# Expert stage: two chunks of an expert as one unit, high and low parts 1024 columns wide

**Trace summary.** The page is one execution under the profiler, slowest core; times in us unless marked ns, Lnnn a source line. Parts: engine busy times, 40 slices in busy tenths (PEclk is TensorE's granted clock), DMA queues, the critical chain, the costliest instruction groups (busy, mean ns, idle before and its releaser), DMA issues.

```text
span 2905.8 us, 98174 instructions
## 1 busy us (share of the span) xinstructions
PE 2719.8 (94%) x29467; PEld 2221.7 (76%) x29467; DVE 2692.9 (93%) x5348; ACT 2526.7 (87%) x6069; POOL 1931.6 (66%) x2168
## 2 busy tenths in 40 slices
PE   0999999999999999999999999999999968978887
PEld 0888888888888888888888888888888847764444
DVE  6999999999999999999999999999999976459998
ACT  0999999999999999999999999999999931129998
POOL 0788878787888888787878888887878730002232
PEclk9999999999999999999999999999999975559999
DMA  6000000000000000000000000000000000000000
GB/s 139 10 10 10 10 10 10 10 9 10 10 10 10 10 10 10 10 10 10 10 10 10 10 10 10 10 10 10 10 10 10 10 2 0 0 0 6 7 7 9
DMA packets 149421, 34.48 MB, mean 12 GB/s; under 512 B 147758, under 2 KB 148270, under 8 KB 148526
## 3 DMA queue, kind: packets, MB, share of 16 engines
q1 hardware_dynamic: 149404, 34.27, 6.2%
HBM read 9.81 MB, written 2.10 MB: 4 GB/s over the span
## 4 chain that ended last, share of the span: by engine, by line
PE 83%; issue 8%; DVE 4%; POOL 3%; DMA 1%; SPq 1%; POOLq 0%; ACT 0%; DVEq 0%; ACTq 0%
PE bank L1054 39%; PE bank L1070 27%; PE bank L1042 11%; POOL xs L480 2%; PE bank L1036 1%; DMA xs<-in_x 1%; PE bank L1160 1%; PE bank L1143 1%; PE bank L1148 1%; PE bank L1153 1%; DVE xs L880 1%; PE bank L1139 1%; POOL xs L487 0%; POOL xs L489 0%; SPq L371 0%
## 5 line engine op out<-in xcount | busy, mean ns | idle before, releaser
L421 POOL TENSOR_TENSOR ptlo<-pt,pthi 128x375 f16<-128x375 f32 x1640 | 1459.3, 902 | 474.4 <-ACT pthi L519 474.3
L1054 PE MATMUL bank<-ablklo,h0hi 125*128 125x150 f16 (+1 forms) x4920 | 1169.1, 238 | 0.0
L1054 PE MATMUL bank<-ablkhi,h0hi 125*128 125x150 f16 (+1 forms) x4920 | 1133.0, 241 | 0.9 <-DVE h0lo L745 0.9
L1054 PE MATMUL bank<-ablkhi,h0lo 125*128 125x150 f16 (+1 forms) x4920 | 1128.7, 239 | 0.0
L745 DVE SCALAR_TENSOR_TENSOR h0lo<-bank,h0hi 125x384 f16<-125x384 f32 x1640 | 905.2, 552 | 45.2 <-ACT h0hi L514 12.6
L519 ACT ACTIVATE pt<-bank 128x375 f32<-128x375 f32 x1640 | 798.3, 487 | 76.2 <-PE bank L1054 3.6
L514 ACT ACTIVATE h0hi<-bank 125x384 f16<-125x384 f32 x1640 | 827.6, 505 | 7.2 <-PE bank L1042 7.0
L519 ACT ACTIVATE pthi<-bank 128x375 f16<-128x375 f32 x1640 | 798.4, 487 | 0.0
L758 DVE SCALAR_TENSOR_TENSOR q<-bank,col,abar 128x375 f32<-128x375 f32 x1230 | 738.1, 600 | 21.3 <-PE bank L1070 0.9
L1042 PEld LDWEIGHTS bank<-w0b,yt 72*128 72x128 f16 x4920 | 400.3, 100 | 232.5 <-DMA yt<-ylo 73.6
L769 DVE TENSOR_REDUCE hbar<-q 128x750 f32 (+1 forms) x615 | 568.0, 924 | 0.2
(11 more groups left out here) (206 smaller groups left out, 2405.7 us busy)
## 6 DMA issues: line engine op xcount, KB each, us to landing
yt<-yhi SPq DMA_DIRECT2D x820, 8.8 KB
yt<-ylo SPq DMA_DIRECT2D x820, 8.8 KB
xs<-in_x SPq DMA_DIRECT2D x10, 720.7 KB, 21.2
xcur<-xs SPq DMA_DIRECT2D x205, 35.2 KB, 2.2
out<-xs SPq DMA_DIRECT2D x16, 128.0 KB, 2.0
ew<-in_ew SPq DMA_DIRECT2D x3, 512.0 KB
bn1row<-in_bn1t SPq DMA_DIRECT2D x1, 320.0 KB, 3.4
bn2row<-in_bn2t SPq DMA_DIRECT2D x1, 160.0 KB, 5.2
```

The costliest lines, as they stand in the source:

```text
L421: pool.tensor_tensor(ptlo[:, s % PBUF, :], pt[:, s % PBUF, :], pthi[:, s % PBUF, :], ALU.subtract)\
L1054: mm = pe.matmul(bank[2 + s % 2][:, c0:c0 + width], h[:, s % HBUF, b * C:(b + 1) * C], a[0:BLOCK, ABASE[b]:ABASE[b] + width], start=first, ...
```

**Old kernel.**

| | before |
|---|---|
| median of 3 runs | 2911.79 us |
| profiled execution | 2907.66 us |
| its span | 2905.8 us |
| busy over the span: PE / VectorE / ScalarE / GpSimd | 94% / 93% / 87% / 66% |
| busy from 2820 to 2860 us (expert stage): PE / VectorE / ScalarE / GpSimd, of 40 us | 33.11 / 37.95 / 39.06 / 11.73 us |
| granted TensorE clock from 2640 to 2860 us | 1.00 |

**Task.**

```python
xf = x.reshape(-1, D)                                   # 8192 x 64, layernormed
gate_logits = xf @ Wg + bg
top_w, top_i = jax.lax.top_k(gate_logits, 2)
top_w = jax.nn.softmax(top_w, axis=-1)
w_dense = jnp.sum(jax.nn.one_hot(top_i, E) * top_w[..., None], axis=1)
out = jnp.zeros_like(xf)
for e in range(E):                                      # E = 8, H = 256, D = 64
    h = jax.nn.gelu(xf @ W1[e] + b1[e], approximate=False)
    out = out + w_dense[:, e:e + 1] * (h @ W2[e] + b2[e])
```

**Change tried.** The two chunks of an expert become one unit in two neighbouring banks (a tile of 1024 columns, `duo`); three such units take turns for the first products, and the fourth holds the second products. First products and GELUs still work on 512 columns each, but the signals between the engines are per unit. A high or low part is one instruction of 1024 columns; ScalarE makes the high part for experts 0, 2, 3, 5 and 7, right behind the unit's two GELUs, and VectorE for experts 1, 4 and 6. First products run two units ahead. Since 8 units don't divide by 3, the loops are unrolled by three quads, with the first three quads and the last outside the loop.

```diff
@@ -84,11 +84,11 @@
 ROUNDS = QUADS // 2
 RTILES = 2 * QUAD
 CHUNKS = 2 * E
-ZBANK = [0, 1, 2, 3, 4, 0, 1, 2, 3, 4, 5, 0, 1, 2, 3, 4]
-SPARE = 6
-BACK = [min(d for d in range(1, CHUNKS + 1) if ZBANK[e - d] == ZBANK[e]) for e in range(CHUNKS)]
-DVE_HIGH = [0, 3, 7, 11, 14]
-ACT_HIGH = [e for e in range(CHUNKS) if e not in DVE_HIGH]
+PAIRS = 3
+TURN = 3
+DVE_HIGH = [1, 4, 6]
+ACT_HIGH = [x for x in range(E) if x not in DVE_HIGH]
+PAIR = 2 * QTOK
 PART = 4
 PARTS = CHUNKS // PART
 XTOP = 2.0 ** 10
@@ -103,7 +103,8 @@
         def sem(name):
             return ctx.enter_context(nc.semaphore(name))
 
-        bank = [ctx.enter_context(nc.psum_tensor(f"bank{n}", [P, 512], F32)) for n in range(8)]
+        duo = [ctx.enter_context(nc.psum_tensor(f"duo{n}", [P, 1024], F32)) for n in range(4)]
+        bank = [duo[n // 2][:, n % 2 * 512:(n % 2 + 1) * 512] for n in range(8)]
 
 
         xs = sb("xs", [P, PADDED * CIN])
@@ -232,8 +233,8 @@
         assert at <= PADDED * CIN
 
         at = attention_at
-        ghi = again(SPARE * QTOK // 2).bitcast(F16)
-        glo = again(SPARE * QTOK // 2).bitcast(F16)
+        ghi = again(PAIRS * PAIR // 2).bitcast(F16)
+        glo = again(PAIRS * PAIR // 2).bitcast(F16)
         ycomb = again(QUAD * E * D)
         assert at <= best_at
 
@@ -326,8 +327,23 @@
 
         block = ctx.enter_context(nc.Block())
 
-        def gbuf(e):
-            return slice(ZBANK[e] * QTOK, (ZBANK[e] + 1) * QTOK)
+        def turn(x, r):
+
+            return (r * E + x) % PAIRS
+
+        def gbuf(x, r):
+            return slice(turn(x, r) * PAIR, (turn(x, r) + 1) * PAIR)
+
+        def quads(eng, body):
+
+            body(0, 0, True)
+            body(1, 1, False)
+            body(2, 2, False)
+            with eng.Fori(1, QUADS // TURN) as i:
+                for r in range(TURN):
+                    body(TURN * i + r, r, False)
+            for j in range(QUADS // TURN * TURN, QUADS):
+                body(j, j % TURN, False)
 
         def alone(eng, semaphore, value):
 
@@ -488,16 +504,14 @@
                 pool.wait_ge(d_pool, PARTS + j * PARTS + PARTS)
                 pool.tensor_tensor(ofin, ofin, h2all[:, bass.ds(j * QUAD * D, QUAD * D)], ALU.add).then_inc(o_done, 1)
 
-            def body(j, behind):
-                if behind:
+            def body(j, r, first):
+                if not first:
                     add_part(j - 1, 3)
                     finish(j - 1)
                 add_part(j, 1)
                 add_part(j, 2)
 
-            body(0, behind=False)
-            with pool.Fori(1, QUADS) as j:
-                body(j, behind=True)
+            quads(pool, body)
             add_part(QUADS - 1, 3)
             finish(QUADS - 1)
 
@@ -589,22 +603,25 @@
             act.wait_ge(c_dve, 3)
             act.activation(egap, den, ACT.Gelu)
 
-            def gelu_of(j, e):
-                act.wait_ge(z_done, j * CHUNKS + e + 1)
-                z = bank[ZBANK[e]][:, :]
-                act.activation(z, z, ACT.Gelu, scale=cols["isz"], bias=eb1[:, e:e + 1]).then_inc(z_act, 1)
-
-            def gelu_high(j, e):
-                act.wait_ge(z_act, j * CHUNKS + e + 1)
-                act.wait_ge(y_prod, CHUNKS + j * CHUNKS + e - BACK[e] + 1)
-                act.activation(ghi[:, gbuf(e)], bank[ZBANK[e]][:, :], ACT.Copy, scale=cols["sg"]).then_inc(g_hi, 1)
-
-            with act.Fori(0, QUADS) as j:
-                for e in range(CHUNKS):
-                    gelu_of(j, e)
-                    if e - 1 in ACT_HIGH:
-                        gelu_high(j, e - 1)
-                gelu_high(j, CHUNKS - 1)
+            def gelu_of(j, x, r):
+                act.wait_ge(z_done, j * E + x + 1)
+                for h in range(2):
+                    z = duo[turn(x, r)][:, h * QTOK:(h + 1) * QTOK]
+                    ins = act.activation(z, z, ACT.Gelu, scale=cols["isz"], bias=eb1[:, 2 * x + h:2 * x + h + 1])
+                ins.then_inc(z_act, 1)
+
+            def gelu_high(j, x, r):
+                act.wait_ge(z_act, j * E + x + 1)
+                act.wait_ge(y_prod, PAIRS + j * E + x - PAIRS + 1)
+                act.activation(ghi[:, gbuf(x, r)], duo[turn(x, r)][:, :], ACT.Copy, scale=cols["sg"]).then_inc(g_hi, 1)
+
+            def body(j, r, first):
+                for x in range(E):
+                    gelu_of(j, x, r)
+                    if x in ACT_HIGH:
+                        gelu_high(j, x, r)
+
+            quads(act, body)
 
         @block.vector
         def _(v):
@@ -623,8 +640,7 @@
             v.memset(w0b[:, :], 0.0).then_inc(s_asplit, 1)
             v.sem_inc(d_dve, 2)
             v.sem_inc(d_pool, PARTS)
-            v.sem_inc(g_lo, CHUNKS)
-            v.sem_inc(y_prod, CHUNKS)
+            v.sem_inc(y_prod, PAIRS)
             v.sem_inc(b_h, 2)
             v.sem_inc(b_h2c, 2)
             v.sem_inc(b_gl, 2)
@@ -994,39 +1010,37 @@
             step(v.tensor_scalar(wds, wd, c["isy"], None, ALU.mult))
 
 
-            def gelu_low(j, e):
-                z = bank[ZBANK[e]][:, :]
-                if e in DVE_HIGH:
-                    n = j * CHUNKS + e
-                    v.wait_ge(y_prod, CHUNKS + n - BACK[e] + 1)
+            def gelu_low(j, x, r):
+                n = j * E + x
+                z = duo[turn(x, r)][:, :]
+                if x in DVE_HIGH:
+                    v.wait_ge(y_prod, PAIRS + n - PAIRS + 1)
                     v.wait_ge(z_act, n + 1)
-                    v.tensor_scalar(ghi[:, gbuf(e)], z, c["sg"], None, ALU.mult).then_inc(g_dvehi, 1)
-                    v.wait_ge(g_dvehi, j * len(DVE_HIGH) + DVE_HIGH.index(e) + 1)
+                    v.tensor_scalar(ghi[:, gbuf(x, r)], z, c["sg"], None, ALU.mult).then_inc(g_dvehi, 1)
+                    v.wait_ge(g_dvehi, j * len(DVE_HIGH) + DVE_HIGH.index(x) + 1)
                 else:
-                    v.wait_ge(g_hi, j * len(ACT_HIGH) + ACT_HIGH.index(e) + 1)
-                v.scalar_tensor_tensor(glo[:, gbuf(e)], z, c["sg"], ghi[:, gbuf(e)], ALU.mult, ALU.subtract)\
+                    v.wait_ge(g_hi, j * len(ACT_HIGH) + ACT_HIGH.index(x) + 1)
+                v.scalar_tensor_tensor(glo[:, gbuf(x, r)], z, c["sg"], ghi[:, gbuf(x, r)], ALU.mult, ALU.subtract)\
                  .then_inc(g_lo, 1)
 
             def weigh(j, k):
 
-                v.wait_ge(y_prod, CHUNKS + j * CHUNKS + (k + 1) * PART)
+                v.wait_ge(y_prod, PAIRS + j * E + (k + 1) * PART // 2)
                 v.wait_ge(d_pool, j * PARTS + (k if k > 0 else PARTS))
                 dst = ycomb[:, k * QTOK:(k + 1) * QTOK].rearrange("p (t e d) -> p t e d", t=QUAD, e=2)
                 src = bank[6 + k % 2][:, :].rearrange("p (t e d) -> p t e d", t=QUAD, e=2)
                 w = wds[:, bass.ds(j * QUAD * E, QUAD * E)].rearrange("p (t e) -> p t e", e=E)[:, :, 2 * k:2 * k + 2]
                 v.tensor_tensor(dst, src, w.unsqueeze(3).broadcast_to([P, QUAD, 2, D]), ALU.mult).then_inc(d_dve, 1)
 
-            def body(j, behind):
-                for e in range(CHUNKS):
-                    gelu_low(j, e)
-                    if behind and e == 1:
+            def body(j, r, first):
+                for x in range(E):
+                    gelu_low(j, x, r)
+                    if x == 0 and not first:
                         weigh(j - 1, PARTS - 1)
-                    if e in (5, 9, 13):
-                        weigh(j, e // PART - 1)
-
-            body(0, behind=False)
-            with v.Fori(1, QUADS) as j:
-                body(j, behind=True)
+                    if x in (2, 4, 6):
+                        weigh(j, x // 2 - 1)
+
+            quads(v, body)
             weigh(QUADS - 1, PARTS - 1)
 
         @block.tensor
@@ -1185,48 +1199,52 @@
             pe.wait_ge(b_x2l, QUADS)
             pe.wait_ge(b_top, 2 * ROUNDS)
 
-            def z_product(j, e):
-
-                for w in (w1hi, w1lo):
-                    mm = pe.matmul(bank[ZBANK[e]][:, :], w[:, e * P:(e + 1) * P], xn2t[:, bass.ds(j * QTOK, QTOK)],
-                                   start=(w is w1hi), stop=(w is w1lo))
+            def z_product(j, x, r):
+
+                for h in range(2):
+                    e = 2 * x + h
+                    for w in (w1hi, w1lo):
+                        mm = pe.matmul(duo[turn(x, r)][:, h * QTOK:(h + 1) * QTOK], w[:, e * P:(e + 1) * P],
+                                       xn2t[:, bass.ds(j * QTOK, QTOK)], start=(w is w1hi), stop=(w is w1lo))
                 mm.then_inc(z_done, 1)
 
-            def y_product(j, e):
-
-                pe.wait_ge(g_lo, CHUNKS + j * CHUNKS + e + 1)
-                part, expert = e // PART, e // 2 % 2
-                if e % PART == 0:
+            def y_product(j, x, r):
+
+                pe.wait_ge(g_lo, j * E + x + 1)
+                part, expert = x // 2, x % 2
+                if expert == 0:
                     pe.wait_ge(d_dve, j * PARTS + part + 1)
-                if e % PART == 0:
```

(49 more changed lines are left out.)

**Effect.** The kernel needs nearly the same time, 0.18% less.

| | before | after |
|---|---|---|
| median of 18 runs each | 2910.24 us | 2904.85 us |
| ratio, 95% interval | | 0.9982 [0.9975, 0.9989] |
| profiled execution's span | 2905.8 us | 2903.1 us |
| first GELU of the expert stage to the end of the span | 294.5 us | 292.1 us |
| one group of 512 tokens in steady state | 17.69 us | 17.53 us |

The change makes the kernel a little faster: the ratio is worth 3.2 to 7.3 us. In a second timing it was 0.9980 [0.9971, 0.9989].

A forecast was written before the change was run, and what follows sets the result against it. ScalarE and VectorE were taken to bound the expert stage almost equally; with less slack, 17.75 us per group against 17.6 gave +2.4 us over 16 groups, plus about 1 us at the end: 2915 us, range 2893 to 2936.

The forecast's parts named there:

- The mechanism: Expert stage: three units in the pipeline leave near 6.0 of 6.6 us, so products come late and ScalarE idles.
- ScalarE gains nothing: ScalarE, expert stage: five wide high parts at 1.10 us plus 0.17 us waiting each; 17.0 us per group against 16.8 before.
- its sum for the ring: From a unit's low part to its banks' next use: products, bias, GELU pair, wide parts; near 6.0 of 6.6 us.
- the base: Expert stage before the change: one group of 512 tokens every 17.6 us, from 264.0 us over 15 groups.
- 17.75 us: Expert stage after the change: likeliest time per group of 512 tokens, from 17.6 to 18.0 us; +2.4 us over 16 groups.
- a wider drain at the end: End of the expert stage: the last unit drains wider, about 1 us more.
- VectorE's 1.20 us for a wide low part: VectorE: eight wide low parts at about 1.20 us instead of two times 0.67, with 0.53 us for added columns.
- 1.32 us for a wide high part before its low part: VectorE: three wide high parts at 1.32 us instead of five of 0.78; with low parts, about 1.0 us less per group.
- The loss of slack: Where VectorE makes high and low, 2.6 us in one piece, next products come late; ScalarE idles some 0.8 us per group.
- The prediction's way to a time that isn't slower: Ring of three stays slack, ScalarE's 17.0 us sets the pace: 17.2 us per group, 2906 us; faster 0.28, same 0.27.

**Why the prediction was wrong.**

The forecast was 2915 us, slower by 3 us, with 45% for slower; the kernel became faster by 0.18% (0.11% to 0.25%). The mechanism was right: three units taking turns leave too little slack, and ScalarE waits for first products that come late behind units with both parts on VectorE. The sizes were not, above all that of ScalarE's wide high part.

**Main cause of the measured gain.** A high or low part of 1024 columns takes less time than two of 512, and the parts lie on the ring that sets the pace: from a unit's GELUs over its high and low part to its second product, and from there to the first product that takes over its banks. With all parts made 512 wide again and the rest of the change left in, a group of 512 tokens took 18.46 us, against 17.69 us before the change and 17.53 us with it. The regrouping alone therefore costs 0.77 us per group, the width gives back 0.93 us (0.43 on VectorE, then 0.50 on ScalarE), and 0.16 us per group is the net, 2.4 us of the 292 to 295 us that the stage takes in the traces. The timed difference is 3.2 to 7.3 us; what there is of it beyond 2.4 us was not found. Unrolling the loops and the new share of the engines were each tried alone in the old kernel and brought nothing (17.69 and 17.73 to 17.75 us per group, times within 0.1%). Another share or order in the changed kernel was not tried, so the 0.77 us are not taken apart.

**The step that failed most: "ScalarE gains nothing".** The prediction gave a wide high part (one instruction of 1024 columns) 1.10 us until the next instruction and let it wait 0.17 us longer for its own GELUs, and so had ScalarE's work at 17.0 us per group. Measured are 1.01 us, and 0.10 to 0.13 us of waiting (two GELUs start at 2803.78 us, the high part at 2805.24 us, 1.46 us later, where 1.33 or 1.34 us would be two GELUs back to back). The sum is then 10.64 + 5 x (1.01 + 0.12) = 16.3 us. For the wait the prediction's own figures, 0.79 less 0.665 us, make 0.125 us and not the 0.17 of its sum. The wide part's duration was 1.11 us and not the 1.23 us in its sum for the ring. It gave the added 512 columns 0.54 us (1.10 less 0.56), nearly the whole price of a 512-wide part; they cost 0.44 us (0.57 to 1.01). The price of a 512-wide part holds a fixed share that a wide one pays once: from 512 to 1024 columns ScalarE's part grew from 0.684 us (mean with ScalarE's parts 512 wide) to 1.113 us, 0.84 ns per column, so that about 0.14 of the 0.57 us are paid once. For VectorE's low part the prediction had made this deduction (0.53 us for the added columns).

Put along the ring as it was measured, the prediction's terms come to 17.8 us: 1.46 + 2.6 + 0.2 + 0.76 + 1.03 = 6.05 from the GELUs of expert 4 to those of expert 7 (GELU pair, both parts on VectorE, bias product, second product, first products), and 5 x 1.33 + 4 x 1.27 = 11.73 on ScalarE from there to the next GELUs of expert 4. Measured are 6.24 and 11.29, together 17.53. ScalarE's high parts were put 0.44 us too long, and 0.19 us, mostly the hand-offs between engines, were left out. The 0.44 us of the four high parts turn a small loss into a small gain.

The Trainium skill's page "VectorE: DVE Perf Modes", section "The TRN2 errata — SBUF-src ops pay a fixed extra latency per instruction", says of instructions that read SBUF that a large tile pays a fixed part once and many small ones pay it each time; its table has a fixed part for PSUM to SBUF as well. By that table (172 cycles and one per column at 1.2 GHz for ScalarE, 120 and one per column at 0.96 GHz for VectorE, without a faster mode) an estimate for 1024 columns is 1.00 us on ScalarE and 1.19 us on VectorE. The trace agrees, if one takes the distance from start to start: 1.01 to 1.02 us and 1.20 us. The durations in the profile are longer, 1.11 and 1.28 us.

**The other failed step: the base.** The prediction took 264.0 us over 15 intervals, 17.60 us, as the group's time before, and set its 17.75 us for a steady group against that. The last interval, without new first products behind it, is 16.43 us; the steady one is 17.69 us. Of the loss of 0.15 us per group that it forecast, 0.09 came from comparing a steady value with a mean that holds a tail. It also allowed about 1 us for a wider drain at the end, where the last interval grew by 0.36 us.

**What held.** VectorE's 1.20 us for a wide low part and 1.32 us for a wide high part before its low part were measured as forecast. The loss of slack came as described but larger: the forecast had ScalarE idle some 0.8 us per group because the products behind a unit with both parts on VectorE come late, and ScalarE idled 1.1 us, with waits of 0.36 and 0.59 us, the latter behind expert 4, whose two parts are VectorE's. So the two errors, too much work and too little waiting on ScalarE, partly cancelled in the 17.75 us. That the ring binds was shown by moving the bias product ahead of TensorE's wait for that low part: 0.28 us per group less with the same work on every engine, and 2898.4 us, 0.33% below the kernel before.

**The other outcome that was named.** The prediction's way to a time that isn't slower was a slack ring with ScalarE's work setting the pace at 17.2 us per group. That isn't what happened: the ring binds, only with shorter parts.

**What to carry to other kernels.**

Cost a wider instruction by its fixed share and its share per column, each from rows of two widths, and take a steady interval, not a mean that holds the last one, as the base. Wider and fewer units buy that fixed share but cost slack where a ring of buffers binds; count the ring's latency against the turns it has, and expect the gain to be the difference of two larger terms (here 0.93 less 0.77 us). Where a ring binds, look for what stands in it without need: the bias product placed ahead of the wait brought 0.28 us per group, more than the 0.16 us of the whole change.

**What the runs showed of the hardware.**

An instruction that reads 1024 columns across two neighbouring PSUM banks lasted 0.43 us longer than one of 512 columns on ScalarE (0.684 to 1.113 us, 0.84 ns per added column) and 0.54 us longer on VectorE (0.744 to 1.281 us for the low part, 1.05 ns per added column). On both engines the next instruction starts before the last has ended when it has nothing to wait for, 0.10 us on ScalarE behind a wide high part and 0.08 us on VectorE between wide low parts. The mean GELU of the same shape took 791 ns in the kernel before and 748 ns in the kernel after; with six high parts on VectorE in the old kernel it was 762 ns. A longer duration did not mean that the engine was taken for longer: in the kernel before, a GELU lasted 0.77 us at 2780.24 and 0.85 us at 2787.72, at the end of a stretch without a wait, and the next instruction started 0.67 and 0.66 us after it; behind a wait of 0.36 us, at 2795.45, it lasted 0.75 us again. Why the duration grows in such a stretch wasn't tested.
